# Masks of the first attention: added by VectorE with the row extremes instead of by TensorE

**Trace summary.** The page is one execution under the profiler, slowest core; times in us unless marked ns, Lnnn a source line. Parts: engine busy times, 40 slices in busy tenths (PEclk is TensorE's granted clock), DMA queues, the critical chain, the costliest instruction groups (busy, mean ns, idle before and its releaser), DMA issues.

```text
span 138.5 us, 3059 instructions; the slowest of 8 cores (137.4 to 138.5 us)
## 1 busy us (share of the span) xinstructions
PE 126.6 (91%) x1172; PEld 91.1 (66%) x1172; DVE 85.6 (62%) x188; ACT 70.9 (51%) x177; POOL 75.5 (55%) x73
## 2 busy tenths in 40 slices
PE   6967989999999989999999999978989999999980
PEld 2436768997788766567657756644745565799970
DVE  0475898978867765428868867575299763343232
ACT  3042967564874448543552450400598875465640
POOL 2316564999999698899699599934100001110001
PEclk9999999999999999999999999999999999999998
DMA  4999999400000589960000000000000000000000
GB/s 115 171 268 268 311 310 304 156 5 2 0 0 5 121 259 316 290 233 2 5 2 5 0 5 0 0 5 0 0 0 0 5 5 0 5 0 0 0 0 19
DMA packets 5214, 11.04 MB, mean 80 GB/s; under 512 B 840, under 2 KB 2256, under 8 KB 5200
## 3 DMA queue, kind: packets, MB, share of 16 engines
q1 hardware_dynamic: 4768, 10.33, 25.2%
q10 hardware_dynamic: 432, 0.52, 1.6%
HBM read 10.79 MB, written 0.07 MB: 78 GB/s over the span
## 4 chain that ended last, share of the span: by engine, by line
PE 52%; issue 13%; DVE 12%; POOL 8%; ACT 6%; DMA 6%; SPq 2%; POOLq 0%; DVEq 0%; ACTq 0%
PE PS L573 7%; PE PS L616 7%; DMA arena_a<-in_pack 6%; PE PS L513 4%; DVE xrd L1040 4%; PE PS L629 3%; POOL kT L1199 3%; POOL kT L1197 3%; PE PS L481 3%; PE PS L470 2%; PE PS L461 2%; PE PS L503 2%; ACT f_hi L907 2%; DVE arena_x L1036 2%; ACT arena_x L916 2%
## 5 line engine op out<-in xcount | busy, mean ns | idle before, releaser
L886 ACT ACTIVATE arena_x<-PS 128x1024 f32<-128x1024 f32 x16 | 15.5, 1024 | 16.7 <-PE PS L573 16.7
L1036 DVE TENSOR_SCALAR arena_x<-arena_x 128x1024 f32<-128x1024 f32 x16 | 15.3, 979 | 10.6 <-ACT arena_x L886 10.6
L573 PE MATMUL PS<-qS,kT 32*128 32x256 f32 x256 | 16.1, 387 | 0.7 <-POOL kT L1199 0.3
L616 PE MATMUL PS<-arena_x,xv 128*32 128x256 f32 x256 | 15.4, 381 | 0.4 <-DVE arena_x L1036 0.4
L573 PEld LDWEIGHTS PS<-qS,kT 32*128 32x128 f32 x256 | 12.6, 184 | 4.2 <-issue 3.1
L115 PE MATMUL PS<-idle 128*128 128x512 bf16 x44 | 12.0, 415 | 1.3 <-POOL idle L1202 1.3
L1216 POOL TENSOR_TENSOR arena_a<-arena_a 128x512 f32<-128x512 f32 x8 | 10.2, 1277 | 5.2 <-DVE arena_a L999 5.2
L616 PEld LDWEIGHTS PS<-arena_x,xv 128*32 128x32 f32 x256 | 8.0, 110 | 6.6 <-DVE arena_x L1036 1.2
L1249 POOL TENSOR_TENSOR xs<-arena_x 128x512 f32<-128x512 f32 x8 | 11.3, 1432 | 0.6 <-DVE arena_x L1036 0.6
L954 ACT ACTIVATE k_t<-PS,arena_a 128x128 f32<-128x128 f32 x32 | 9.1, 365 | 5.0 <-PE PS L755 5.0
L1249 POOL TENSOR_TENSOR xs_b<-arena_x 128x512 f32<-128x512 f32 x6 | 9.7, 1631 | 3.5 <-DVE arena_x L1036 3.5
(11 more groups left out here) (177 smaller groups left out, 289.8 us busy)
## 6 DMA issues: line engine op xcount, KB each, us to landing
arena_a<-in_experts SPq DMA_DIRECT2D x8, 514.0 KB, 9.8
arena_a<-in_pack SPq DMA_DIRECT2D x2, 512.0 KB, 9.5
arena_x<-in_pack SPq DMA_DIRECT2D x4, 256.0 KB, 10.7
arena_a<-in_pack SPq DMA_DIRECT2D x3, 256.0 KB, 9.1
xwq<-in_pack SPq DMA_DIRECT2D x1, 512.0 KB
x_wo<-in_pack SPq DMA_DIRECT2D x1, 512.0 KB
f_wqk<-in_pack SPq DMA_DIRECT2D x1, 512.0 KB
ctx_tok<-in_pack ACTq DMA_DIRECT2D x1, 256.0 KB, 3.3
```

What stands on the lines that cost most here:

```text
L573: last = pe.matmul(PS[:, SB + i, c * S:(c + 1) * S], kT[r, n, part, ks], qS[r, n % 2, part * S:(part + 1) * S], start=(part == 0), stop=(p ...
L616: last = pe.matmul(PS[32 * i:32 * i + 32, out_bank(n), part * S:(part + 1) * S], xv[:, 2 * j + c, 4 * n + i, part, :], xp[:, s % 2, i, c, ...
L886: act.activation(xp[:, s % 2, 2 * m:2 * m + 2, :, :].rearrange("p i c n -> p (i c n)"), PS[:, SB + 2 * m:SB + 2 * m + 2, :].rearrange("p a ...
L1036: dve.tensor_scalar(p, p, CLIP_LO, CLIP_HI, ALU.max, ALU.min).then_inc(x_clip, 1)
```

**Starting point.**

- time, median of 3 runs: 140.25 us (139.91 to 140.31)
- profiled execution, its own time: 140.24 us
- its span on the slowest core: 138.5 us
- spans of the 8 cores: 137.4 to 138.5 us
- TensorE matmul busy: 126.6 us (91%)
- TensorE weight load busy: 91.1 us (66%)
- VectorE busy: 85.6 us (62%)
- GpSimd busy: 75.5 us (55%)
- ScalarE busy: 70.9 us (51%)
- chain that ended last: TensorE, VectorE, GpSimd: 52%, 12%, 8%

**Reference program.**

```python
q, k = rope(q), rope(k)
s = jnp.einsum('bhid,bhjd->bhij', q, k) / D_HEAD
mask = (i < j)[None, None]
s = s - 1e30 * mask
p = jax.nn.softmax(s, axis=-1)
o = jnp.einsum('bhij,bhjd->bhid', p, v)
return jnp.einsum('bhid,hdm->bim', o, wo)
```

**Modification.** VectorE adds the mask (from `const`, f32) to the scores, negates the sum, writes it back to PSUM and takes the row minimum, in one instruction for each row tile. ScalarE's exponential then reads the negated scores with `scale=-1.0`. TensorE's mask product is left out.

```diff
+FAR = 3e38
...
             def head_scores(u):
 
-                pe.wait_ge(p_mask, 2)
                 pe.wait_ge(a_sum, u + 1)
                 wait(pe, a_prob, 2 * u - 2)
                 s = PS[:, SB + u % 2, 0:3 * P]
                 q, kk = rot[:, u % 2, 0, 0:S], rot[:, u % 2, 0, S:2 * S]
-                pe.matmul(s, ident16[:], mask16[:, 0:3, :], start=True, stop=False, skip_group_check=True)
-                pe.matmul(s[:, 0:S], q[:, 0:P], kk, start=False, stop=False, skip_group_check=True)
+                pe.matmul(s[:, 0:S], q[:, 0:P], kk, start=True, stop=False, skip_group_check=True)
                 pe.matmul(s[:, S:3 * P], q[:, P:S], kk[:, P:S], start=False, stop=True,
                           skip_group_check=True).then_inc(a_S, 1)
...
                         act.activation(PS[:, SB + u % 2, cols], PS[:, SB + u % 2, cols], ACT.Exp,
-                                       bias=nmax[:, u % 2, i:i + 1], accum_out=den[:, u % 2, i:i + 1])\
+                                       bias=nmax[:, u % 2, i:i + 1], scale=-1.0,
+                                       accum_out=den[:, u % 2, i:i + 1])\
                            .then_inc(a_exp, 1)
...
                     s = bank(SB + u % 2)
-                    dve.tensor_reduce(nmax[:, u % 2, 0:1], s[:, 0:S], AX.X, ALU.max, negate=True)
-                    dve.tensor_reduce(nmax[:, u % 2, 1:2], s[:, S:3 * P], AX.X, ALU.max, negate=True)\
-                       .then_inc(a_max, 1)
+                    dve.wait_ge(in_const, 16)
+                    for i, w in enumerate((S, P)):
+                        last = dve.tensor_tensor_reduce(s[:, S * i:S * i + w], s[:, S * i:S * i + w],
+                                                        const[:, C_MASK:C_MASK + w], -1.0, FAR, ALU.add, ALU.min,
+                                                        nmax[:, u % 2, i:i + 1])
+                    last.then_inc(a_max, 1)
```

**Predicted.** The prediction took TensorE to bound the kernel in the first attention's head loop. Removing mask products saves 1.3 us, less 0.3 us returned, is 1.0 us: from 140.25 to 139.25 us, range 138.6 to 140.4 us.

**Effect.** Run time went down by 0.83%.

| | before | after |
|---|---|---|
| time, median of 6 runs each | 140.20 us (139.91 to 140.31) | 139.02 us (138.92 to 139.10) |
| ratio, 95% interval | | 0.9917 (0.9906 to 0.9929) |
| profiled execution, its own time | 140.24 us | 138.95 us |
| its span on the slowest core | 138.5 us | 137.1 us |

The interval of the ratio, times 140.2 us, is a gain of 0.99 to 1.32 us.

What follows compares the result with a forecast made beforehand.

Steps and rivals of the forecast that it cites:

- TensorE bounds the kernel there, and a mask product is a 0.16 us piece of its chain: First attention's head loop: the chain of waits stays on TensorE, each head's mask product being 0.16 us of it.
- Eight products, 1.3 us: TensorE, first attention: removing eight mask products of 0.16 us each takes 1.3 us off the chain.
- The score product's weights load under the product before it, so nothing comes back: TensorE, each head: the first score product's weights can load under the preceding product, so none of the 1.3 us returns.
- A second source costs nothing, and the fused operations take 0.45 and 0.31 us: VectorE's two maxima per head: from 0.417 and 0.280 us to near 0.45 and 0.31, some 0.03 each for the accumulator.
- The rival that it named strongest: VectorE's fused operations: two cycles per element or long start-up, 0.5 us or more per head; about 141.0 us; slower, chance 0.13.
- That time comes back in the last head, and perhaps about head 5: 0.1 to 0.3 us: VectorE's longer maxima delay TensorE's transposes in the last head, perhaps again about head 5: 0.1 to 0.3 us returned.
- The gain passes whole to GpSimd's key sums: Behind the first attention: TensorE's gain before the first normalisation passes on whole, as GpSimd's key sums start after its statistics.

**Why the prediction was right, and where its steps missed.**

The measured outcome, 1.18 us less (0.99 to 1.32 us by the interval), has one main cause: TensorE's mask products left a chain on which TensorE works without a gap. The stretch of the chain from TensorE's transposes of the context, right behind head 0's scores, to its last value product fell from 31.54 to 30.62 us on every core. With the products put back and all else of the change kept it was 31.54 us again, and with them issued twice 32.52 us. With the 0.15 us ahead of the stretch that makes 1.07 us, which is inside the interval of both comparisons of the changed kernel (0.99 to 1.32 us here, 0.66 to 1.25 us on another chip whose clock held). The last 0.11 us of the medians' difference is not assigned: the start of the stretch alone differs by 1.0 us among the cores of one execution.

- **TensorE bounds the kernel there, and a mask product is a 0.16 us piece of its chain.** Right, as those runs show.
- **Eight products, 1.3 us.** This term was too large, since it multiplied one row by eight without following each head. Seven count. Six lie in the stretch: doubling them added 0.98 us. Head 0's lies ahead of it and was worth 0.15 us together with the wait for the mask. Head 1's falls in a piece that ScalarE sets, from the context's transposes to the first ones of probabilities, which took 4.27 us with no, one or two products in head 1.
- **The score product's weights load under the product before it, so nothing comes back.** Right in heads 2 to 7, whose wide score products take 0.43 us on the chain with the mask product ahead of them and without it; wrong in head 0 on the cores where TensorE stands idle until GpSimd has added that head's rotated terms: there the mask product (0.32 us) had covered the load, and the wide score products grew from 0.43 to 0.70 us. So all but 0.05 us of the product came back, and the other 0.10 us of the 0.15 is a shorter `issue` piece ahead of it (0.14 to 0.04 us), which the prediction did not have.
- **A second source costs nothing, and the fused operations take 0.45 and 0.31 us.** Nearly: 0.427 and 0.329 us. Each also has a second instruction of 0.140 us that reads the accumulator, which the prediction held only as 0.03 us, a guess that no row of before showed; with what overlaps, the pair holds VectorE 0.06 us longer per head, as estimated. The rival that it named strongest, two cycles per element and 0.5 us or more per head, did not come: the wide operation took 427 ns against 417 for the plain maximum.
- **That time comes back in the last head, and perhaps about head 5: 0.1 to 0.3 us.** The size and the first place missed. Without masks and with plain maxima the stretch was 30.54 us, so the fused operations give back 0.08 us, nearly all in head 5, the prediction's second place, where the transposes took 0.40 instead of 0.33 us. In the last head nothing came back. The prediction saw that the probabilities there are written just before TensorE needs them, and took the maxima for what sets that moment. What stands between is seen in the kernel before (core 3; first a line of the chain, then one of VectorE's timeline):

```profile
40.45 0.23 PE PS L110
```

```profile
40.72 0.69 DVE L971 TENSOR_TENSOR kT<-PS,x_cos 128x512 f32<-128x512 f32 x1
```

and in the kernel after (core 6, the same two views):

```profile
39.10 0.23 PE PS L111
```

```profile
38.68 0.43 DVE L986 CUSTOM_DVE_ANT_0 PS<-PS,const 128x256 f32<-128x256 f32 x1
39.03 0.14 DVE L986 DVE_READ_ACCUMULATOR2_ANT nmax<- 128x1 f32 x1
39.03 0.33 DVE L986 CUSTOM_DVE_ANT_0 PS<-PS,const 128x128 f32<-128x128 f32 x1
39.28 0.14 DVE L986 DVE_READ_ACCUMULATOR2_ANT nmax<- 128x1 f32 x1
39.37 0.69 DVE L971 TENSOR_TENSOR kT<-PS,x_cos 128x512 f32<-128x512 f32 x1
39.98 0.68 DVE L973 TENSOR_TENSOR k_t<-PS,x_sin 128x512 f32<-128x512 f32 x1
...
40.77 0.74 DVE L1016 TENSOR_SCALAR arena_a<-PS,rden 128x256 f32<-128x256 f32 x2
```

Before it divides, VectorE multiplies a tile of keys by the cosines (L971) and sines (L973). TensorE ends that tile at 39.33 us, and the multiplication starts at 39.37, 0.04 us later; before the change the two times were 40.68 and 40.72 us. VectorE waits for this tile either way, and maxima that are 0.06 us longer disappear in the wait: from the start of the wide one to that of the multiplication it took 0.70 us before and 0.69 us after, where head 1, without such a wait, took 0.53 and 0.59 us. From the start of the wide maximum to the end of the division it took 2.84 us before (40.02 to 42.86) and 2.83 us after (38.68 to 41.51).

- **The gain passes whole to GpSimd's key sums.** Right: the first of them starts 2.1 us after the stretch's end in both (44.98 to 47.10 us before, 43.64 to 45.76 us after), and all that follows the stretch took 93.5 us in both.

The forecast of 1.0 us less came out near 1.18 us because a removal taken too large (1.3 us against 1.15, six pieces of 0.16 to 0.18 us and 0.15 us) met a give-back taken too large (0.3 us against 0.08). That the two errors nearly cancel is luck. Both point to the same omission: each head was not followed on its own.

**What to carry to other kernels.**

A piece that repeats on the chain is worth its length only in the iterations where the chain runs through it (here seven of eight): count them one by one, and see what ran in its shadow, such as the weight load that made 0.43 us into 0.70 in head 0. An operation that feeds a critical result can grow for free as long as another wait ends between the two, and by no more than that wait leaves (here 0.06 us, where it left 0.17: 0.70 us against 0.53 without such a wait); look for the last wait before the result, not for the operation's distance to it. Compare busy times core by core: the slowest core of one profile need not be that of the other (core 3 before, core 6 after).

**What the runs showed of the hardware that was not expected.**

**Leaving the mask products out went with a lower granted clock on one chip (a mean of 0.962 on cores 0 to 3 without any, against 0.977 for the kernel before).** On the first chip of the experiments the kernels without the products in heads 2 to 7 lost more than they saved, 1.005 (1.002 to 1.008) and 1.0043 (1.0003 to 1.0082) of the kernel before. The windows (us, busy time and instructions by engine, granted clock third from the end), first without any mask, core 2:

```profile
22.00:26.00 4.00, 4.00 (x27) 3.71 (x26) 3.63 (x9) 2.38 (x8) 3.31 (x3) 0.83 0.80 273
26.00:30.00 4.00, 4.00 (x22) 3.56 (x21) 2.62 (x8) 2.29 (x7) 4.00 (x4) 0.81 0.04 14
30.00:34.00 4.00, 4.00 (x20) 3.09 (x20) 2.75 (x6) 2.47 (x7) 3.40 (x4) 0.81 0.00 2
```

Then with the product back in all heads, core 0:

```profile
22.00:26.00 4.00, 4.00 (x30) 3.69 (x29) 3.57 (x11) 2.68 (x8) 2.78 (x3) 1.00 0.88 282
26.00:30.00 4.00, 4.00 (x26) 3.56 (x25) 3.21 (x11) 2.81 (x9) 4.00 (x4) 1.00 0.06 20
```

And the same kernel with the product back, on core 4, of the other die:

```profile
22.00:26.00 4.00, 4.00 (x26) 3.68 (x25) 3.23 (x11) 2.29 (x7) 2.74 (x3) 0.81 0.81 274
26.00:30.00 4.00, 4.00 (x26) 3.61 (x25) 2.90 (x8) 2.88 (x8) 4.00 (x4) 0.98 0.04 13
```

TensorE is busy throughout all three, yet the granted clock fell from 1.00 to 0.81 in the first, and the stretch took 33.0 us on that die. The fall is not peculiar to kernels without the products: with them back it came on cores 4 to 7, for some 4 us (stretch 32.3 us), and with them doubled on cores 6 and 7. Without them, or with those of heads 0 and 1 alone, it came on all eight cores, for some 16 us on cores 0 to 3 and 8 us on cores 4 to 7. These lengths are from one profiled execution of each kernel. Over the runs that were compared on that chip the mean clock of cores 0 to 3 was 0.977 for the kernel before, 0.976 and 0.975 with the products kept or doubled, and 0.962 and 0.961 with all or six of them left out. On cores 4 to 7 it was 0.975, then 0.973 and 0.977, then 0.969 and 0.968. What makes the clock fall is not shown. In the kernel without masks it was back at 1.00 from 38 to 46 us on all eight cores, with TensorE busy throughout (8.00 us of 8), and on the chips where it held, the profiled executions of the kernel before, the changed one and the one without masks kept 1.00 on all eight cores from 12 to 120 us. That packing TensorE's work more densely brings the fall on is a reading of these means, not shown by a run of its own, and the changed kernel was not run on that chip. So the gain of 0.99 to 1.32 us is shown for chips on which the clock holds; elsewhere it stays open.
